# Token table by one-hot matmuls, x stored in contiguous blocks, scan inputs loaded ahead, skip term as a product

**Profiler page.** One profiled execution on the slowest core, in us unless ns is written; L12 is line 12 of the kernel. 1 busy time (PEld: TensorE's weight loads), 2 busy tenths in 40 slices (PEclk: granted clock), 3 DMA queues, 4 the chain that ended last, 5 costly groups with the idle time before them and its releaser, 6 DMA issues. The chain is left out here.

```text
span 3015.6 us, 44807 instructions; the slowest of 8 cores (2942.4 to 3015.6 us)
## 1 busy us (share of the span) xinstructions
PE 2501.7 (83%) x14757; PEld 1197.3 (40%) x14757; DVE 1227.3 (41%) x1824; ACT 1063.8 (35%) x1826; POOL 369.0 (12%) x399
## 2 busy tenths in 40 slices
PE   3778659969798897693679999999999864799999
PEld 2444224434344443341334444444444321344444
DVE  3443435422232332231656555554555541243322
ACT  3443225323233343241556455454555440000000
POOL 0000311101111111011122111111111000000000
PEclk8788879989899999896889999999999987899999
DMA  8322253355646644526465545636452439354341
GB/s 195 118 102 67 16 94 95 87 109 106 120 91 128 116 97 92 108 60 123 126 149 136 120 104 122 129 100 140 96 124 67 94 78 214 114 197 155 125 168 42
DMA packets 227213, 340.97 MB, mean 113 GB/s; under 512 B 122498, under 2 KB 184272, under 8 KB 210992
## 3 DMA queue, kind: packets, MB, share of 16 engines
q0 software_dynamic: 54368, 156.36, 28.4%
q1 hardware_dynamic: 166096, 180.17, 18.6%
q10 hardware_dynamic: 6528, 1.57, 0.2%
HBM read 880.49 MB, written 96.54 MB: 324 GB/s over the span
## 5 line engine op out<-in xcount | busy, mean ns | idle before, releaser
L783 PE MATMUL psumAll<-xnTb,wx 128*128 128x512 bf16 x2176 | 498.2, 384 | 38.0 <-issue 35.8
L1386 PE MATMUL psumAll<-wz,xnTb 128*128 128x512 bf16 x1536 | 349.4, 381 | 9.7 <-DVE z L1576 9.6
L1828 PE MATMUL psumAll<-wo,ygc 128*128 128x512 bf16 x1536 | 336.6, 381 | 24.7 <-DVE acc L1784 24.7
L1432 PE MATMUL psumAll<-wbuf,hd 128*128 128x512 bf16 x1248 | 304.4, 388 | 35.2 <-ACT yst L1507 35.2
L783 PEld LDWEIGHTS psumAll<-xnTb,wx 128*128 128x128 bf16 x2176 | 212.4, 99 | 293.7 <-issue 56.1
L765 PE MATMUL psumAll<-wbuf,upbuf 128*128 128x512 bf16 x1248 | 304.2, 400 | 0.0
L930 DVE SCALAR_TENSOR_TENSOR cacc<-psumAll,convw_s,cacc 128x1023 f32<-128x1023 f32 (+2 forms) x204 | 260.6, 1277 | 11.4 <-DVE cacc L930 0.5
L1343 POOL DMA_INDIRECT wbuf<-wdn,wi x152 | 152.0, 1000 | 756.5 <-PE psumAll L1432 750.3
L1828 PEld LDWEIGHTS psumAll<-wo,ygc 128*128 128x128 bf16 x1536 | 149.8, 98 | 210.3 <-issue 33.7
L1386 PEld LDWEIGHTS psumAll<-wz,xnTb 128*128 128x128 bf16 x1536 | 144.2, 98 | 171.7 <-issue 14.0
L1432 PEld LDWEIGHTS psumAll<-wbuf,hd 128*128 128x128 bf16 x1248 | 122.4, 99 | 187.3 <-issue 50.0
(11 more groups left out here) (215 smaller groups left out, 3017.5 us busy)
## 6 DMA issues: line engine op xcount, KB each, us to landing
ys<-yst SPq DMA_DIRECT2D x156, 128.0 KB
wx<-wx POOLq DMA_DIRECT2D x34, 512.0 KB
xt<-x SPq DMA_DIRECT2D x16, 1024.0 KB, 6.6
wz<-wz POOLq DMA_DIRECT2D x8, 2048.0 KB, 26.1
xg<-xgst SPq DMA_DIRECT2D x64, 256.0 KB
xc<-xg SPq DMA_DIRECT2D x128, 128.0 KB
ygt<-ygs SPq DMA_DIRECT2D x128, 128.0 KB
ygc<-ygt SPq DMA_DIRECT2D x16, 1024.0 KB, 6.9
```

The lines of the kernel that those rows point to most:

```text
L783: m = e.matmul(pb[conv_bank(n, b2)][:, :], wx[j % 3][:, k * 128:(k + 1) * 128], self.xnT[:, k, t0:t0 + 512], start=(k == 0), stop=(k == KT ...
L1386: m = e.matmul(pb[0][:, :], self.xnT[:, j, c * CH:(c + 1) * CH], wz[fs % 2][:, j * 512:(j + 1) * 512], start=(j == 0), stop=(j == KT - 1))
L1432: m = e.matmul(pb[6][:, :], hd[b % 2][:, j * 128:(j + 1) * 128], w[:, j * 512:(j + 1) * 512], start=(j == 0), stop=(j == 7))
L1828: m = e.matmul(pb[n % 4][:, :], ygc[t % 3][:, j * 128:(j + 1) * 128], wo_block(s, j), start=(j == 0), stop=(j == 31))
```

**Starting point.**

- time, median of 3 runs: 3181.78 us (2969.24 to 3284.99)
- the profiled execution: own time, span of its slowest core: 3017.19 us, 3015.6 us
- spans of its 8 cores: 2942.4 to 3015.6 us
- busy share PE, DVE, ACT, POOL: 83%, 41%, 35%, 12%
- DMA packets under 512 B: 122498 of 227213
- output projection L1828, idle before, on VectorE's L1784: 24.7 us
- diagonal part of the skip term L1418, 1024 matmuls of 64 columns: 79.5 us busy

**Task.**

```python
xn = _layernorm(x)
x = x + mamba(xn, ...) + moe(xn, ...)

def mamba(hidden_states, ...):                 # H=2048, I=4096, N=128, 64 heads of 64
    zxbcdt = hidden_states @ in_proj_w.T
    z, xBC, dt = jnp.split(zxbcdt, [I, I + (I + 2 * N)], axis=-1)
    xBC = silu(causal_conv4(xBC) + conv_b)
    x, B, C = jnp.split(xBC, [I, I + N], axis=-1)
    dt = jnp.clip(softplus(dt + dt_bias), 0, 100)
    X, Adt = x.reshape(b, l, 64, 64) * dt[..., None], -exp(A_log) * dt
    # chunked scan: Y_diag = (C B^T * L) X inside a chunk,
    # states carried over the chunks, Y_off = C prev_state exp(A_cum)
    y = Y_diag + Y_off
    y = y + x.reshape(b, l, HEADS, P) * D[None, None, :, None]     # the skip term
    yf = rmsnorm(y) * silu(z)
    return (norm_w * yf) @ out_proj_w.T

def moe(x, ...):                               # 8 experts, top 2, hidden 1024
    logits = jnp.tanh(xt @ Wg1.T) @ Wg2.T
    scores = softmax over the two largest logits, 0 elsewhere
    h = silu(einsum('td,ehd->teh', xt, Wup) + bup)
    down = einsum('teh,eoh->teo', h, Wdown) + bdown
    return einsum('te,teo->to', scores, down)
```

**Change tried.**

- Token table: 32 indirect scatters from GpSimd into a zeroed DRAM table, and a load of it, are replaced by one-hot matrices made on VectorE and 32 accumulating matmuls. The up-projections start at half 10 in place of 16 and are laid over 57 halves in place of 51. The store of a block's hidden rows is issued one half earlier on SyncE's queue.
- `xg` is laid out as `[32, 2, 128, 1024]`: a half's store is one contiguous 2 KB piece for each partition in place of eight of 256 B, and stage 3 loads four items of x at a time.
- The first inputs of the scan are loaded at half 60 of stage 2 (constants at half 40) into the area of the z weights, not at the start of stage 3. The decay columns are loaded group by group.
- Skip term: a VectorE product `XD = x * D` for each item and one 512-column matmul with the identity, in place of 8 matmuls of 64 columns with diagonal matrices.
- Down-projections and the transposes of y share two banks of PSUM in a ring; before, each had one bank. The rows have four staging buffers, not three.
- Stage 4: the first `ygc` tile and then the scores are loaded, the residual tiles last; the expert-bias matmuls come after the first output matmul groups.

```diff
-        U0, U1, N2 = 16, 67, 15
+        U0, U1, N2 = 10, 67, 9
@@ phase2, sync
-                    e.dma_start(
-                        self.xg_h[hf * HT:(hf + 1) * HT, (j - 2) * 128:(j - 1) * 128].rearrange(
-                            "(t p) c -> p t c", t=8),
-                        xgst[i % 2][:, :].rearrange("p (t c) -> p t c", t=8)
-                    ).then_inc(s_xst[i % 2], 16)
-                if n == 8:
+                    e.dma_start(self.xg_h[j - 2, hf], xgst[i % 2][:, :]
+                                ).then_inc(s_xst[i % 2], 16)
+                if n == 3:
                     e.wait_ge(s_r, r(0, "scoT"))
                     e.dma_start(self.scoh_h, scoT).then_inc(s_sco, 16)
-                    e.wait_ge(s_sc, 16 * 32)
-                    e.dma_start(tkr, self.tok_h[:, :]).then_inc(s_tk, 16)
...
-                for u in ups(n + 1):
+                for u in ups(n + 2):
                     if u % 2 == 1:
                         store_h(u // 2)
+                if n == PRE:          # 60
+                    e.wait_ge(s_sp, 16 * 24)
+                    e.wait_ge(s_gw, 32)
+                    e.wait_ge(s_ws, 16)
+                    self.load_cols(e, 0)
...
+                    for k in range(3):
+                        self.load_dl(e, k)
+                        self.load_dr(e, k)
...
+                    self.load_x(e, 0)
+                    for k in range(2):
+                        self.load_z(e, k)
+                    e.wait_ge(s_hst, 32)
+                    for b in range(2):
+                        self.load_h(e, b)
@@ phase2, pool
-                if n in (3, 5):
-                    if n == 3:
-                        e.wait_ge(s_z, 16)
-                        e.wait_ge(s_r, r(0, "sli"))
-                    for i in range((n - 3) * 8, (n - 1) * 8):
-                        t = i % NTT
-                        e.indirect_dma_start(
-                            self.tok_h.rearrange("b (c o) -> (b c) o", o=1),
-                            bass.IndirectOffsetOnAxis(self.sli[:, i:i + 1], 0),
-                            cst[:, C_TOK + t:C_TOK + t + 1], None,
-                            bounds_check=last, oob_is_err=False).then_inc(s_sc, 16)
@@ phase2, tensor
                 elif name == "tk":
-                    e.wait_ge(s_tk, 16)
-                    m = e.transpose(pb[7][:, 0:NBLK], tkr, self.idf[0:NBLK, 0:NBLK])
+                    e.wait_ge(s_r, r(0, "posh1"))
+                    for i in range(32):
+                        m = e.matmul(pb[7][:, 0:2 * NBLK], posh[:, i * 128:(i + 1) * 128],
+                                     vals[:, i, :], start=(i == 0), stop=(i == 31))
@@ phase2, vector
+            def slot_blocks():        # 128 x 32 x 39 and 40 one-hot and value arrays
+                e.tensor_tensor(ge40, bc(sdiv, NBLK + 1), bm(bio, 32), ALU.is_ge
+                                ).then_inc(s_r, 1)
+                e.tensor_tensor(oh39, ge40[:, :, 0:NBLK], ge40[:, :, 1:NBLK + 1], ALU.subtract
+                                ).then_inc(s_r, 1)
...
@@ phase3, tensor
+                e.matmul(pb[5][:, :], self.id16[:, :], XD[k % 2][:, :], start=True, stop=False)
+                x = x_item(k)
                 for h in range(8):
-                    out = pb[5][:, h * PP:(h + 1) * PP]
-                    xh = xc[k % 4][:, h * PP:(h + 1) * PP]
-                    e.matmul(out, di[:, h * CH:(h + 1) * CH], xh, start=True, stop=False)
-                    m = e.matmul(out, Mt[k % 3][:, h * CH:(h + 1) * CH], xh,
-                                 start=False, stop=True)
+                    m = e.matmul(pb[5][:, h * PP:(h + 1) * PP],
+                                 Mt[k % 3][:, h * CH:(h + 1) * CH],
+                                 x[:, h // 2, (h % 2) * PP:(h % 2 + 1) * PP],
+                                 start=False, stop=(h == 7))
@@ phase3, down and ygt
-                if n >= 1:
-                    e.wait_ge(s_de, n)
+                ring_free(e, ("d", n))     # the job two places before in the ring
+                bank = ring_bank(("d", n)) # pb[6 + place % 2]
@@ phase3, vector
+            def skip_x(k):
+                e.tensor_tensor(XD[k % 2][:, :].rearrange("p (j c) -> p j c", j=4), x_item(k),
+                                dfx[fs % 2][:, :].rearrange("p (j c) -> p j c", j=4), ALU.mult
+                                ).then_inc(s_xD, 1)
@@ phase4, sync
-            load(0)
+            e.dma_start(ygc[0][:, :], self.ygt_h[0]).then_inc(s_yg[0], 16)
             e.dma_start(scoT[:, :]...)
-            load(1)
-            load(2)
+            for t in range(1, 3):
+                e.dma_start(ygc[t][:, :], self.ygt_h[t]).then_inc(s_yg[t], 16)
+            for t in range(3):
+                e.dma_start(acc[t][:, :], self.x_h[t * 128:(t + 1) * 128, :]
+                            ).then_inc(s_x[t], 16)
@@ phase4, tensor
-            e.wait_ge(s_sc, 16)
-            e.wait_ge(s_bd, 16)
-            bias(0)
             for n, (t, s) in enumerate(order):
-                if n in (1, 2):
-                    bias(n)
...
                 m.then_inc(s_om, 1)
+                if n < 3:
+                    if n == 0:
+                        e.wait_ge(s_sc, 16)
+                        e.wait_ge(s_bd, 16)
+                    bias(n)
```

More of the change, by code:

```diff
@@ L158, in wd_piece, with scan_inputs, carve @@
         return self.wbuf[q // 2][:, (q % 2) * (WROW // 4):(q % 2 + 1) * (WROW // 4)]
+    def scan_inputs(self):
+        at = [0]
+        def carve(n, f32=False):
+            t = self.early[:, at[0]:at[0] + n]
+            at[0] += n
+            return t.bitcast(F32) if f32 else t
+        self.ea = [carve(256, True) for b in range(2)]
+        self.gg = [carve(256, True) for b in range(2)]
+        self.w16 = [carve(128) for b in range(2)]
+        self.dl = [carve(CH)[0:27] for b in range(4)]
+        self.dr = [carve(1024)[0:27] for b in range(3)]
+        self.xc = [carve(2048) for b in range(2)]
+        self.hd = [carve(HE) for b in range(2)]
+        self.z16 = [carve(512) for b in range(3)]
+        self.zt = [carve(1024, True) for b in range(2)]
+        self.y = [carve(512) for b in range(2)]
+        self.sq = carve(512)
+        self.s_cst = [self.sem(f"decay_cols_loaded{b}") for b in range(2)]
+        self.s_dc = self.sem("dcol_loaded")
+        self.s_nw = self.sem("nw_loaded")
+        self.s_one = self.sem("dl_ones")
+        self.s_neg = self.sem("dr_selectors")
+        self.s_dl = [self.sem(f"dl_loaded{b}") for b in range(4)]
+        self.s_dr = [self.sem(f"dr_loaded{b}") for b in range(3)]
+        self.s_x = [self.sem(f"xc_loaded{b}") for b in range(2)]
+        self.s_zl = [self.sem(f"z_loaded{b}") for b in range(3)]
+        self.s_hd = [self.sem(f"hd_loaded{b}") for b in range(2)]
@@ new lines, in load_cols, with load_dl @@
+    def load_cols(self, e, fs):
+        b = fs % 2
+        e.dma_start(self.ea[b], self.eag_h[0, fs]).then_inc(self.s_cst[b], 16)
+        e.dma_start(self.gg[b], self.eag_h[1, fs]).then_inc(self.s_cst[b], 16)
+        e.dma_start(self.w16[b], self.w_h[fs]).then_inc(self.s_cst[b], 16)
+    def load_dl(self, e, k):
+        fs, c = divmod(k, NCH)
+        e.dma_start(self.dl[k % 4][0:24, :],
+                    self.csB_h[c, fs * 8:fs * 8 + 8].rearrange("h i l -> (h i) l")
+                    ).then_inc(self.s_dl[k % 4], 16)
@@ L416, in phase2 @@
         ut = [us[:, 5632 + b * 512:6144 + b * 512] for b in range(2)]
-        ws = [self.wz[b][:, :].bitcast(F32) for b in range(2)]
+        ws = [self.wz[b].bitcast(F32) for b in range(2)]
         uu, ab, dt, aa = [ws[0][:, k * 1024:(k + 1) * 1024] for k in range(4)]
@@ L421, in phase2 @@
         csm, rr, ea = uu, ab, aa
-        spl = [x.bitcast(BF16) for x in (lnd, dt, dsx, aa)]
+        gx = ab
+        spl = [x.bitcast(BF16) for x in (lnd, dt, dsx, clS)]
         w16s = self.smallS[:, :].bitcast(BF16)[:, 0:NCH * NH]
@@ L660, in pool @@
                     rows(1)
+                if n == 40:
+                    e.wait_ge(s_sp, 16 * 24)
+                    e.wait_ge(s_gw, 32)
+                    for b in range(4):
+                        e.dma_start(self.dl[b][24:27, :], self.one3_h).then_inc(self.s_one, 16)
+                    for b in range(3):
+                        e.dma_start(self.dr[b][0:24, :], self.negHE_h).then_inc(self.s_neg, 16)
                 for u in ups(n):
@@ L1147, in phase3 @@
         st = contextlib.ExitStack()
[L1148 to L1153, removed]
+        btok = self.btok
+        ea, gg, w16, dl, dr, xc = self.ea, self.gg, self.w16, self.dl, self.dr, self.xc
+        hd, z16, zt, y, sq = self.hd, self.z16, self.zt, self.y, self.sq
+        s_dl, s_dr, s_x, s_zl, s_hd = self.s_dl, self.s_dr, self.s_x, self.s_zl, self.s_hd
+        wz = [self.sb(f"wzs{b}", [128, KT * 512], BF16, st) for b in range(2)]
+        dfx = [self.sb(f"dfx{b}", [128, 512], BF16, st) for b in range(2)]
         P32 = self.sb("P32", [128, 512], F32, st)
```

(30 more changed lines are left out.)

336 lines of the change are left out of this document (177 added, 159 removed), and 4 rows, old and new, of the table r.

**Predicted.** TensorE was taken to bound the kernel, so the gain comes from its 514 us of idle time: about 100 us in stage 2, 85 in stage 3, 10 in stage 4, 195 off 3017, about 2820 us; 8 in 10 between 2720 and 2980.

**Effect.** Run time went down by 4.5%.

The changed kernel takes 2899.8 us in the median of 4 runs (2853.28 to 3106.89), the kernel before 3094.15 us in runs on the same chips. The ratio is 0.955, with a 95% interval of 0.9414 to 0.9685; it is taken of executions in which neither die ran at a lowered clock, so it is nearer to 1 than the ratio of the two medians. The profiled execution took 2863.81 us, with spans from 2800.7 to 2862.0 us on the 8 cores.

A forecast was written before the change was run, and what follows sets the result against it.

The forecast's parts named there:

- The direction: Whole kernel: faster by over 2% with chance 0.93, within 2% 0.05, slower 0.02.
- the forecast of 100 us: Stage 2: shorter waits for the eviction of x, the row transposes and up weights sum to about 100 us.
- The 29.4 us wait on the eviction of x: Stage 2: SyncE's queue stands behind 32 scatters before storing x; without them 38 of 44.1 us go.
- 42 of 58.5 us of waits of the row transposes: Stage 2: transposes wait for the hidden rows' eviction, held by a late store; issued earlier, about 42 of 58.5 us go.
- The waits for up weights shrink by 20 us: Stage 2: 256 B stores leave the DMA engines and blocks spread over 57 halves; about 20 of 57.5 us go.
- Stage 3 gains 85 us: Stage 3: inputs loaded ahead, the two-bank ring and the skip term sum to about 85 us.
- The ring of two banks: Stage 3: the two-bank PSUM ring takes away about 28 of 35.2 us of waits.
- The loading ahead: Stage 3: inputs loaded ahead remove two waits at the start, 38 us, and some 10 us of later waits.
- The skip term is worth little: Stage 3: one 512-column matmul streams as many columns as the 8 of 64 it replaces; about 10 us.
- In stage 4 most of what the scores' wait frees comes back: Stage 4: the 42.8 us wait goes, most returns as a longer wait on VectorE's `acc`; 10 us counted.

**Why the forecast held in sum and missed in its steps.**

The forecast was 195 us off the profiled span, 2820 us in all; in the profiles the slowest core gained 153.6 us, the median core 129 us, and the measured median is 2899.8 us, inside the range of 2720 to 2980 us. The direction was safe for the reason given: TensorE bounds the kernel, it had 514 us of idle time, and the change takes waits away. Its busy time fell only by 23 us. That the sum came as near as it did is in part luck. In stage 2 the forecast of 100 us stands beside 92 us measured, but the waits for the eviction of x fell by 33 us (45.6 to 12.8 in the median of the cores) for another cause than the one named, the waits for up weights grew where 20 us were to go, and 25 us of gaps went that were in no term.

The main cause of the outcome lies in stage 2, the x projection with the up-projections laid over it, which went from 1098.7 to 1006.6 us. Three things that were late there, the scatters of the token table, the store of hidden rows and the start of the up-projections, give 60 of these 92 us back when undone together (1067.1 us). The late store alone gives 30 us back (1036.3 us), and the scatters and the old start of the up-projections another 31 us on top of it. The scatters alone give 43 us back (1049.7 us), but part of that is a gather that the changed kernel needs earlier than the kernel before did. Loading the scan's inputs at the start of the scan again gives 15 us back ahead of it. The last 17 us of the stage are not assigned. On the whole kernel the three things undone together cost 49 of the 129 us that the median span had gained.

Step by step:

- **The 29.4 us wait on the eviction of x was put down to SyncE's queue standing behind the scatters.** Wrong. The wait stands at 1404 us, at the end of stage 2, 1000 us after the scatters. ScalarE had waited 26.16 us there for a store of hidden rows, which was issued at 1369.6 us and took until 1395 us to land, where the median of these stores lands in 3.2 us; with the store issued one half late again the waits at the end of the stage went from 9.4 to 21.2 us. The total of a line of waits was read without asking when its longest one happened. On four of the cores 21 to 29 us of such waits did stand close behind the scatters, but there, on the core that was followed, it was a store of x that SyncE had issued and that landed late (issued at 389.9 us, landed at 432.2).
- **The scatters were given no cost of their own.** Missed. Issued again into a table that nobody reads they cost 43 us, so the price is not that of a queue waiting for the table. On half of the cores it shows as gaps of 2 to 3 us between single matmuls (14 to 29 us) and a shorter wait for a gather, on the others as 45 to 48 us of waiting for that gather alone: GpSimd was busy issuing scatters for 44 us and started the up weights 38 us later. Before the change, when no gather was due so early, the gaps were 35.8 us on the slowest core and 25 us in the median, and their row, "issue", was left out of the forecast.
- **42 of 58.5 us of waits of the row transposes go with the earlier store.** Right in kind and too small in size: all of it went (median 51.5 us before, none after). ScalarE's wait for that store fell from 202.8 us on the slowest core to 4 us or less on every core.
- **The waits for up weights shrink by 20 us, since small packets leave the DMA engines.** Wrong. They grew from 54.3 to 68.7 us in the median. With x stored in 256 B pieces again stage 2 took 1001.2 us and the whole kernel a ratio of 0.9553, the same as the changed kernel's 0.955: the small packets cost nothing. The term took these waits as standing by themselves. A TensorE that is held up less asks for the weights sooner: with the late store put back, its wait for weights fell from 68.7 to 42.7 us while the row transposes waited 65.5 us and the x transposes 12 us more, and its idle time in the stage rose by only 30 us.
- **Stage 3 gains 85 us.** The terms were of the right kind and oversized; it gained 41 us. The ring of two banks, counted at 28 us, took away the 31.1 us of waits for the rows' eviction, but with one bank each the stage took only 15 us more. The loading ahead was counted at 38 us for two waits at the start and 10 us for later ones, and is worth 21 to 23 us in all, 15 of them ahead of the stage. Neither of the two waits went whole: where TensorE had waited 16.3 us for a constant it waits 11.6 us for a product of VectorE, and the wait of 21.7 us for decay rows, 24 us into the scan, became one of 11 us at 29 us. With the z weights loaded later the waits for decay rows in the first 200 us fell from 23.9 to 8.2 us, a wait of 14 us on the stores of rows came in their place, and the stage took 979.4 us. The DMA engines' share was 0.58 to 0.75 over these 200 us on the slowest core and 0.48 over the rest of the scan; that the transfers as a whole set the time there is likely and was not shown. Effects of 5 to 8 us on this stage are smaller than its spread of 952 to 974 us between runs that leave it alone.
- **The skip term is worth little.** Right: the block takes 0.45 us an item after and 0.47 us before. The reordering of the decay matmuls was not seen at all. It takes 26 us of busy time off TensorE, of which the stage shows 8 us: with the old matmuls TensorE's idle time there was 56.7 us and not 72.8.
- **In stage 4 most of what the scores' wait frees comes back, and 10 us stay.** Right in kind, and all of it came back: 560.2 us before and 560.0 us after. The 42.8 us wait went, the wait for VectorE's sums of the output rows, `acc`, grew from 24.7 to 46.0 us and the wait for the loads of `ygc` from 8.5 to 27.9 us, since the expert rows of the third tile land behind the output weights, about 125 us after the last decay matmul in both kernels.

What stays open: all changes of stage 3 undone together, except the loads of x and the fourth staging tile, bring back 25 of its 41 us. That the other 16 us come from these two is read from the waits and was not run. Why three runs with a longer stage 2 had a stage 3 of only 952 to 958 us, where the two others that leave it alone have 969 and 974 us, was not found either; TensorE's idle time in it was 56 to 61 us there and 71 to 73 us in the two others. It makes the effects on the whole span smaller than those on stage 2.

**What to carry to other kernels.**

Before a wait is put down to a cause, look up when its longest instance happens and follow it one engine further: the wait of TensorE on ScalarE was ScalarE's wait on a store, and that was one place in a queue and a slow landing. Read the row for which the profile names no cause, too: 25 us of gaps stood there. Price a removed wait below its row when other loads stand behind it, for TensorE then meets the next load sooner: here 65.5 us of waits at one line were worth 30 us of the stage, and 24.8 us at another were worth 15. Moving a load off the way of an urgent one moves its own traffic onto something else: with 4 MB of z weights moved, 16 us of waits for decay rows went and the stage was no shorter.

**What the runs showed of the hardware that was not expected.**

- While GpSimd issues 32 indirect scatters of 128 values each, over some 44 us when they were put back, TensorE does one matmul in 2 to 3.5 us on some cores, though it waits for nothing that the profile shows: 25 to 29 us on three of the cores when they were put back, 33 to 36 us on cores 4 to 7 before the change. In another run cores 1 to 3 showed the gaps (26 to 34 us) and cores 4 to 7 did not. The cause was not found. The Trainium skill, "Runtime: NRT & Kernel Launch", section Instruction fetch mechanics, says that an engine's sequencer fetches its instructions in 16 KiB blocks over a DMA queue of its own. The trace of the kernel before has two queues of the kind "instruction". From 340 to 400 us on core 7, where the 16 gaps stand, they moved one packet each (packets, MB, share of the engines), so the gaps are not fetches one by one:

```profile
q14 instruction: 1, 0.01, 0.2%
q8 instruction: 1, 0.02, 0.1%
```

- Four matmuls with 512 columns, two with a contraction of 27 and two with 128, start 0.32 us apart when they alternate and take 0.98 us in all when paired, against 1.19 us. At the same granted clock, matmuls of one kind start 0.21 to 0.22 us apart.
- The stores of hidden rows (256 KB) land in 3.2 us in the median and in up to 33.2 us on the same core (core 7, kernel before), in 2.0 and up to 27.5 us in the changed kernel.
- 65,536 packets of 256 B in place of 8,192 of 2 KB changed neither the kernel's time (0.9553 against 0.955) nor TensorE's waits for up weights (68.5 against 68.7 us).
